# Turning the rows of seven experts by DMA in a two-layer network with routed experts

## The chip, the cores and the metric

One core of a Trainium2 chip runs the whole program in one launch. The metric is the device time of that launch in microseconds. Engines are called as the profile calls them: PE (TensorE, matrix multiply), DVE (VectorE), ACT (ScalarE), POOL (GpSimd) and SP (SyncE, which here only issues transfers). Each takes its own instructions in order; they meet in semaphores. A transfer raises its semaphore by 16 when it has landed.

## The reference

The input is 2 sequences of 1024 tokens with 256 channels. Two residual layers follow: a gated recurrence and a feed-forward block with quantised weights, then an attention with decaying sums and a block of eight experts. Only the last block is touched. Cut to that:

```python
probs = softmax(xr @ Wg); gate_vals, expert_idx = top_k(probs, 2)
# each expert takes at most C slots; the kernel has 640
dispatched = xr[dispatch_mask.reshape(-1) % S].reshape(E, C, d)   # 8 x 640 x 256
h = relu(einsum('ecd,edf->ecf', dispatched, w1))                  # d = 256, f = 1024
expert_out = einsum('ecf,efd->ecd', h, w2)
out = weighted sum of each token's two expert rows
```

## The kernel before

Values that must keep single precision are carried as two half-precision parts, a rounded one (H) and the rest (L), and a product is three matmuls (H by H, H by L, L by H). The rows that go into the experts are stored in memory (`xrows`) in that form: 256 H values, 256 L values and a few tags (token number, first expert, two weights), 520 half-precision numbers a row.

For each expert there are CAP = 640 slots, taken as ST = 5 blocks of 128. `gather` (POOL, line 559) fetches the rows of a block by a list of indices into XD, with one slot on each partition; XD has two halves, one for even and one for odd experts. A matmul wants the channels on the partitions, so each block must be turned: it consists of 2C = 4 squares of 128 x 128 (two halves of the channels, H and L). `turn_rows` (PE, line 1354) turns the four squares by matmuls with the identity into a PSUM bank, and `rows_turned` (ACT, line 936) copies the bank into XDT, which has two halves as well.

An expert on PE has two parts. In the f stretch, eight tiles f of the 1024 hidden channels are made, each in two halves u of 320 slots: six matmuls into one of four PSUM banks. ACT writes relu as FH (line 943), DVE the rest as FL (line 1902), and PE may use a bank again when DVE has read it. In the tiles f = 3 to 7, PE turns one block of the next expert after the two halves. In the second part, five blocks of 128 slots take 24 matmuls each; ACT scales the result into YS (line 952), and POOL adds the rows to the output by an indirect transfer (`send`, line 575).

The weights of an expert come through one staging buffer for each matrix. SP loads them (`load_weights`, lines 431 and 434, 1 MB each) once POOL has finished with the buffer. DVE rounds them at the end of an expert's f stretch (line 1913), for the next expert, and POOL makes the L part (line 566). The order on POOL is written out: the split for expert e+1, the gathers for e+2, the sends of e. Before the gathers, POOL waits until PE has turned the rows of e, which lie in the same half of XD. SP's queue holds nothing but the weight loads in this stage, and PE, ACT and DVE run the experts in loops in pairs.

Of the kernel before, what the change touches and what calls it, by code (L numbers as in the profile page):

```python
# [7 lines left out]
F32 = mybir.dt.float32  # L8
F16 = mybir.dt.float16
# [6 lines left out]
P = 128  # L16
# [18 lines left out]
ST = CAP // P  # L35
CW = CAP // 2
ROW = 2 * D + 8
TAG_TOKEN, TAG_FIRST, TAG_GATE = D, D + 1, D + 2
WIN = 32
LEVELS = [1, 2, 4, 8, 16, 32, 64]  # L40
# [103 lines left out]
def build(nc, x, consts, small, b1row, inT, memT, w0T, w1T, gateT, upT, downT, sdown, wqkv, wout, wg, w1, w2, out):  # L144
# [8 lines left out]
    with ctx:  # L153
        xrows = nc.dram_tensor("xrows", [1 + B * L, ROW // 2], F32, kind="Internal").ap()


        X = sb("X", [P, NT, D])
        K = sb("K", [P, K_END])
        SM = sb("SM", [P, S_END])
# [30 lines left out]

        ARENA = 33660
        arena = sb("arena", [P, ARENA])

        class Cut:
            def __init__(self, at=0):
# [87 lines left out]
        W2H = cut([2, FM, D], F16)  # L285
        W2L = cut([2, FM, D], F16)
        assert cut.at <= b_end
        XD = cut([2, ST, ROW], F16)
        XD32 = XD.rearrange("p a s r -> p (a s r)").bitcast(F32).rearrange("p (a s r) -> p a s r", a=2, r=ROW // 2)
        XDT = cut([2, 2 * C, CAP], F16)  # L290
        FH = cut([FM, CAP], F16)
        FL = cut([FM, CAP], F16)
# [67 lines left out]
        w1_high, w2_high = sem("w1_high"), sem("w2_high")  # L360
        u0_ready, scores_read, offset_ready = sem("u0_ready"), sem("scores_read"), sem("offset_ready")
        wide_placed, windows_ready, a_rest = sem("wide_placed"), sem("windows_ready"), sem("a_rest")
        xd_ps, xd_ready, didx_ready, f_ps, fh_ready, fl_ready, y_ps, y_ready, y_sent = (
            sem("xd_ps"), sem("xd_ready"), sem("didx_ready"), sem("f_ps"), sem("fh_ready"), sem("fl_ready"),
            sem("y_ps"), sem("y_ready"), sem("y_sent"))
# [31 lines left out]
        @block.sync  # L397
        def _(sp):
            xv = x.rearrange("b (j p) d -> p (b j) d", p=P)
            sp.dma_start(K[:, :], consts).then_inc(consts_in, 16)  # L400
            sp.dma_start(SM[:, :], small).then_inc(small_in, 16)
            for n in range(NG):
                t0 = a_tiles(n)[0]
                sp.dma_start(X[:, t0:t0 + CH, :], xv[:, t0:t0 + CH, :]).then_inc(x_in[n], 16)
            for dst, src in ((inT_s, inT), (memT_s, memT), (w0T_s, w0T)):
                sp.dma_start(dst[:, :, :], src.rearrange("(c p) n -> p c n", p=P)).then_inc(att_in, 16)
            sp.dma_start(w1T_s[:, :], w1T).then_inc(att_in, 16)
            sp.dma_start(b1_s[:, :], b1row).then_inc(att_in, 16)
            sp.dma_start(sdown_s[:, :], sdown).then_inc(rest_in, 16)
            sp.dma_start(wg_s[:, :, :], wg.rearrange("(c p) n -> p c n", p=P)).then_inc(rest_in, 16)  # L410

            for n, w in enumerate((gateT, upT, downT, wqkv, wout)):
                cols = w.shape[0] // P * w.shape[1]
                dst = WST[:, 0:cols]
                if n < 3:
                    dst = dst.bitcast(I32)
                if n:
                    sp.wait_ge(stage_used, n)
                sp.dma_start(dst.rearrange("p (c n) -> p c n", n=w.shape[1]),
                             w.rearrange("(c p) n -> p c n", p=P)).then_inc(stage_in, 16)  # L420

            sp.wait_ge(zeros_ready, 1)
            sp.dma_start(xrows[0:1, :], ZR[0:1, 0:ROW // 2]).then_inc(rows_stored, 16)
            for i in range(ST):
                sp.dma_start(out[B * L + i * P:B * L + (i + 1) * P, :], ZR[:, 0:D]).then_inc(stored, 16)

            sp.wait_ge(x2_ready, NT)
            def load_weights(e, first):
                if not first:
                    sp.wait_ge(w1_split, e)  # L430
                sp.dma_start(W1S, w1[bass.ds(e, 1), :, :].rearrange("e (c p) f -> p (e c) f", p=P)).then_inc(w1_in, 16)
                if not first:
                    sp.wait_ge(w2_split, e)
                sp.dma_start(W2S, w2[bass.ds(e, 1), :, :].rearrange("e (f p) d -> p (e f) d", p=P)).then_inc(w2_in, 16)

            load_weights(0, True)

            def store_rows(n):

                ts = slice(n * GT, (n + 1) * GT)  # L440
                dst = xrows[1 + n * G:1 + (n + 1) * G, :].rearrange("(t p) r -> p t r", p=P)
                sp.wait_ge(r_rows, n + 1)
                sp.dma_start(dst[:, :, 0:TAG_TOKEN], ROWS32[:, ts, 0:TAG_TOKEN]).then_inc(rows_stored, 16)
                sp.wait_ge(tags_ready, n + 1)
                sp.dma_start(dst[:, :, TAG_TOKEN:ROW // 2], ROWS32[:, ts, TAG_TOKEN:ROW // 2]).then_inc(rows_stored, 16)

            for n in range(NG):
                sp.wait_ge(x3_ready, GT * (n + 1))
                sp.dma_start(out[n * G:(n + 1) * G, :].rearrange("(t p) d -> p t d", p=P), X[:, GT * n:GT * n + GT, :])\
                  .then_inc(stored, 16)  # L450
                store_rows(n)
            sp.wait_ge(xd_in[0][ST - 1], 16)
            load_weights(1, False)
            with sp.Fori(1, E // 2) as i:
                for par in range(2):
                    load_weights(i * 2 + par, False)

        @block.gpsimd
        def _(pool):
# [93 lines left out]
            def gather(e):  # L553

                if e >= 2:
                    pool.wait_ge(xd_ps, (e - 1) * ST)
                    pool.wait_ge(didx_ready, e - 1)
                for s in range(ST):
                    nc.gpsimd.indirect_dma_start(XD32[:, e % 2, s], None, xrows,  # L559
                                                 bass.IndirectOffsetOnAxis(TABLE[:, e, s:s + 1].bitcast(U32), 0))\  # L560
                      .then_inc(xd_in[e % 2][s], 16)

# [28 lines left out]
        def _(act):  # L591
# [347 lines left out]
            def expert(e, par, first, last):  # L939
                for f in range(FM):  # L940
                    for u in range(2):
                        act.wait_ge(f_ps, e * (2 * FM) + 2 * f + u + 1)
                        a(nc.scalar.activation(FH[:, f, u * CW:(u + 1) * CW], PS[2 + 2 * (f % 2) + u][:, 0:CW], ACT.Relu),  # L943
                          fh_ready)
                    if f >= FM - ST and not last:
                        rows_turned(e + 1, 1 - par, f - (FM - ST))
                if not first:
                    act.wait_ge(y_sent, e * (16 * ST))
                act.wait_ge(didx_ready, e + 1)
                for s in range(ST):  # L950
                    act.wait_ge(y_ps, e * ST + s + 1)
                    a(nc.scalar.activation(YS[:, s, :], PS[6 + s % 2][:, 0:D], ACT.Copy, scale=GW[:, s:s + 1]), y_ready)  # L952
# [10 lines left out]
        def _(pe):  # L963
# [393 lines left out]
            def expert(e, par, pair, last, first=False):  # L1357
                pe.wait_ge(w1_split, e + 1)
                for f in range(FM):
                    fs = slice(f * P, (f + 1) * P)  # L1360
                    if f >= 2:
                        pe.wait_ge(fl_ready, e * (2 * FM) + 2 * (f - 1))
                    for u in range(2):
                        if first and f == 0 and u:
                            turn_rows(0, 0, 0, 3)
                            turn_rows(0, 0, 0, 4)
                        o = PS[2 + 2 * (f % 2) + u][:, 0:CW]
                        us = slice(u * CW, (u + 1) * CW)
                        if f == 0:
                            pe.wait_ge(xd_ready, e * ST + -(-(u + 1) * CW // P))  # L1370
                        for c in range(C):
                            ins = parts(o, (W1H[:, par, c, fs], W1L[:, par, c, fs]),
                                        (XDT[:, par, c, us], XDT[:, par, C + c, us]), HALVES3, c == 0, c == C - 1)
                        ins.then_inc(f_ps, 1)
                    if f >= FM - ST and not last:
                        turn_rows(e + 1, 1 - par, pair + par, f - (FM - ST))
                pe.wait_ge(w2_split, e + 1)
                for s in range(ST):
                    if s >= 2:
                        pe.wait_ge(y_ready, e * ST + s - 1)  # L1380
                    o = PS[6 + s % 2][:, 0:D]
                    ss = slice(s * P, (s + 1) * P)
                    for f in range(FM):
                        if s == 0:
                            pe.wait_ge(fl_ready, e * (2 * FM) + 2 * (f + 1))
                        ins = parts(o, (FH[:, f, ss], FL[:, f, ss]), (W2H[:, par, f, :], W2L[:, par, f, :]), HALVES3,
                                    f == 0, f == FM - 1)
                    ins.then_inc(y_ps, 1)
# [575 lines left out]
```

## Time and profile before

| | us |
|---|---|
| median of 3 runs | 569.46 |
| lowest, highest | 564.52, 569.69 |
| profiled execution | 569.68 |
| its span, first to last instruction | 567.8 |

| engine | busy us | share of the span |
|---|---|---|
| PE (matmul) | 491.3 | 87% |
| PEld (weight load) | 333.3 | 59% |
| DVE | 341.0 | 60% |
| ACT | 268.8 | 47% |
| POOL | 242.4 | 43% |

Mean clock granted to PE: 0.923 of full speed. The experts begin at about 340 us and end on PE at about 558 us. The times in the profile are those of one execution and count from its first instruction. A matmul's bar overlaps the bar of the one before it, so what PE needs for a piece of work is read from the distance between two points, not from the sum of bars. Where a row ends in square brackets, these hold the idle time of the engine before it and what ended it. "SPq" is SP issuing a transfer; the transfer itself runs later on the 16 DMA engines.

### The profile page before, as it was taken

The numbers are of one execution on the slowest core, as the hardware profiler recorded it, in microseconds if no ns is written. First come the engines' busy times: TensorE is split into PE (matmuls) and PEld (weight loads), VectorE is DVE, ScalarE is ACT, GpSimd is POOL, SyncE is SP. The second block draws the span as 40 slices with busy tenths as digits, with TensorE's granted clock in tenths as the row PEclk, the third lists the DMA queues.
The fourth block names the chain that finished last, engine by engine and source line by source line (L and its number), as shares of the span: only waits on it lengthen the run. The fifth ranks groups of instructions, "written<-read, shape, count | busy, mean of one in ns | idle before, by whom it ended". The sixth has DMA issues, their size and how long they took to land.

```text
span 567.8 us, 10418 instructions
## 1 busy us (share of the span) xinstructions
PE 491.3 (87%) x4094; PEld 333.3 (59%) x4094; DVE 341.0 (60%) x823; ACT 268.8 (47%) x511; POOL 242.4 (43%) x168
## 2 busy tenths in 40 slices
PE   0778999799898899896954779999999999999993
PEld 0522556564444446444524647878787878888882
DVE  4996888855669679678896815251616152524320
ACT  1699474215475474470556525262625253535330
POOL 4100003041342242433023061778696978787823
PEclk9995999899899999897887568999999999999997
DMA  8000011120000000000902244374645545464323
GB/s 279 6 1 1 3 52 58 58 66 1 1 1 1 1 0 2 1 1 0 298 1 74 77 84 159 102 140 134 112 162 81 185 57 193 48 192 51 37 23 35
DMA packets 30927, 39.42 MB, mean 69 GB/s; under 512 B 4515, under 2 KB 26661, under 8 KB 30885
## 3 DMA queue, kind: packets, MB, share of 16 engines
q1 hardware_dynamic: 23204, 28.26, 15.2%
q0 software_dynamic: 7680, 10.57, 12.0%
q8 instruction: 29, 0.48, 0.3%
q14 instruction: 14, 0.11, 0.1%
HBM read 28.70 MB, written 10.13 MB: 68 GB/s over the span
## 4 chain that ended last, share of the span: by engine, by line
PE 65%; DVE 18%; ACT 8%; issue 4%; POOL 2%; DMA 2%; SPq 0%; DVEq 0%; POOLq 0%
PE psum L965 60%; DVE arena L1661 2%; PE psum L1354 1%; PE psum L1165 1%; DVE XNB L394 1%; DMA X<-in_x 1%; DVE st L1413 1%; DVE arena L1675 1%; DVE arena L1678 1%; PE psum L993 1%; DMA arena<-xrows,arena 1%; DVE arena L1658 1%; POOL arena L521 1%; DVE arena L1720 1%; POOL arena L559 1%
## 5 line engine op out<-in xcount | busy, mean ns | idle before, releaser
L965 PE MATMUL psum<-arena 128*128 128x256 f16 (+6 forms) x2680 | 252.5, 261 | 5.6 <-issue 2.3
L965 PEld LDWEIGHTS psum<-arena 128*128 128x128 f16 (+5 forms) x2680 | 189.5, 103 | 57.7 <-issue 12.2
L1902 DVE SCALAR_TENSOR_TENSOR arena<-psum,arena 128x320 f16<-128x320 f32 x128 | 62.8, 491 | 121.3 <-ACT arena L943 121.0
L943 ACT ACTIVATE arena<-psum 128x320 f16<-128x320 f32 x128 | 56.0, 437 | 42.8 <-PE psum L965 39.3
L566 POOL TENSOR_TENSOR arena<-arena 128x2048 f16<-128x2048 f32 x14 | 63.0, 4517 | 30.1 <-DVE arena L1913 30.1
L575 POOL DMA_INDIRECT out<-arena x40 | 62.8, 1570 | 24.3 <-ACT arena L952 13.8
L952 ACT ACTIVATE arena<-psum,arena 128x256 f32<-128x256 f32 x40 | 18.9, 474 | 84.4 <-PE psum L965 84.4
L559 POOL DMA_INDIRECT arena<-xrows,arena x40 | 40.7, 1017 | 26.1 <-DVE arena L1879 15.1
L506 POOL TENSOR_TENSOR arena<-arena 128x512 f16<-128x512 f32 (+1 forms) x24 | 28.0, 1171 | 47.3 <-ACT arena L811 47.3
L514 POOL TENSOR_TENSOR arena<-arena 128x512 f32<-128x512 f32 x8 | 12.8, 1606 | 57.6 <-DVE arena L1675 57.6
L965 PE MATMUL psum<-downQ,arena 128*128 128x256 f16 x192 | 30.5, 312 | 7.1 <-DVE X L1714 4.5
L491 POOL TENSOR_TENSOR arena<-arena 128x512 f32<-128x512 f32 x2 | 2.8, 1400 | 70.9 <-ACT arena L676 70.9
L965 PEld LDWEIGHTS psum<-downQ,arena 128*128 128x128 f16 x192 | 18.4, 108 | 19.5 <-issue 6.0
L936 ACT COPY arena<-psum 128x512 f16<-128x512 f16 x40 | 23.2, 581 | 13.2 <-PE psum L1354 13.1
L1641 DVE SCALAR_TENSOR_TENSOR arena<-psum,SM,arena 128x512 f32<-128x512 f32 (+1 forms) x24 | 17.6, 746 | 15.5 <-ACT arena L805 13.5
L805 ACT ACTIVATE arena<-psum,SM 128x512 f32<-128x512 f32 (+1 forms) x24 | 16.1, 685 | 18.9 <-PE psum L965 18.9
L604 ACT ACTIVATE lnv<-mv,K 128x4 f32<-128x4 f32 x16 | 4.7, 295 | 39.2 <-DVE mv L1408 38.9
L965 PE MATMUL psum<-w1H 128*128 128x256 f16 x135 | 22.0, 319 | 0.0
L1004 PE MATMUL psum<-K,arena 128*128 128x128 f32 x32 | 6.9, 397 | 16.9 <-DMA b_s<-in_b1row 13.9
L965 PE MATMUL psum<-outH,arena 128*128 128x256 f16 x64 | 15.0, 330 | 7.1 <-POOL arena L521 3.8
L965 PE MATMUL psum<-arena,K 128*128 128x512 f32 x20 | 13.4, 778 | 8.6 <-ACT arena L687 4.5
L965 PE MATMUL psum<-xhB,gateQ 128*128 128x512 f16 (+1 forms) x48 | 18.4, 383 | 1.9 <-DVE arena L1641 1.8
(227 smaller groups left out, 842.6 us busy)
## 6 DMA issues: line engine op xcount, KB each, us to landing
arena<-in_w SPq DMA_DIRECT2D x16, 1024.0 KB, 4.9
X<-in_x SPq DMA_DIRECT2D x4, 512.0 KB, 7.5
out<-X SPq DMA_DIRECT2D x4, 512.0 KB, 6.4
xrows<-arena SPq DMA_DIRECT2D x4, 512.0 KB
WST<-in_downT SPq DMA_DIRECT2D x1, 768.0 KB, 5.4
WST<-in_wqkv SPq DMA_DIRECT2D x1, 768.0 KB, 5.7
WST<-in_gateT SPq DMA_DIRECT2D x1, 704.0 KB, 5.9
WST<-in_upT SPq DMA_DIRECT2D x1, 704.0 KB, 4.3
```

Source lines behind the costliest of these rows:

```text
L506: g(nc.gpsimd.tensor_tensor(hL[0:rows, m, :], HF[0:rows, m, :], hH[0:rows, m, :], ALU.subtract), hl_ready)
L514: g(nc.gpsimd.tensor_tensor(OF[:, c], PQ[:, c], KVS[:, c], ALU.mult), of0_ready)
L559: nc.gpsimd.indirect_dma_start(XD32[:, e % 2, s], None, xrows, bass.IndirectOffsetOnAxis(TABLE[:, e, s:s + 1].bitcast(U32), 0))\
L566: g(nc.gpsimd.tensor_tensor(lo[:, par], stage, hi[:, par], ALU.subtract), done)
L575: nc.gpsimd.indirect_dma_start(out, bass.IndirectOffsetOnAxis(DIDX[:, e, s:s + 1].bitcast(U32), 0), YS[:, s, :], None, compute_op=ALU.add) ...
L805: a(nc.scalar.activation(SGt[0:rows, m % 2, :], PS[2 + m % 2][0:rows, :], ACT.Silu, scale=SM[0:rows, S_SG + m:S_SG + m + 1]), silu_ready)
L936: a(nc.scalar.copy(XDT[:, par, :, s * P:(s + 1) * P], PS[s % 2][:, 0:C * P].bitcast(F16).rearrange("p (q n) -> p q n", n=P)), xd_ready)
L943: a(nc.scalar.activation(FH[:, f, u * CW:(u + 1) * CW], PS[2 + 2 * (f % 2) + u][:, 0:CW], ACT.Relu), fh_ready)
L952: a(nc.scalar.activation(YS[:, s, :], PS[6 + s % 2][:, 0:D], ACT.Copy, scale=GW[:, s:s + 1]), y_ready)
L965: return nc.tensor.matmul(o, l, r, start=start, stop=stop)
L1641: v(V.scalar_tensor_tensor(HF[0:r, m, :], PS[4 + m % 2][0:r, :], SM[0:r, S_SU + m:S_SU + m + 1], SGt[0:r, m % 2, :], ALU.mult, ALU.mult), ...
L1902: v(V.scalar_tensor_tensor(FL[:, f, us], PS[2 + 2 * (f % 2) + u][:, 0:CW], 0.0, FH[:, f, us], ALU.max, ALU.subtract), fl_ready)
```

## The change

The blocks of experts 1 to 7 are turned by transfers that SP issues, one for each square of 128 x 128, from XD straight into XDT: 4 for a block, 20 for an expert, 140 in all. PE no longer calls `turn_rows` and ACT no longer calls `rows_turned` for these experts; expert 0 keeps both. PE waits for all 20 transfers of an expert (semaphore `xd_turned`) before the first group of its f stretch. On SP the 20 stand behind the two weight loads of the same expert and in front of those of the next; each block waits for its gather, and the first also until PE has finished the f stretch of the expert two before. POOL waits for `xd_turned` in place of `xd_ps` before it gathers into a half of XD again (from expert 3 on). SP's loop is written out. Rows in XD stand 528 numbers apart instead of 520, and the arena is the first buffer in SBUF.

```diff
+XROW = 2 * D + 16
...
-        XD = cut([2, ST, ROW], F16)
-        XD32 = XD.rearrange("p a s r -> p (a s r)").bitcast(F32).rearrange("p (a s r) -> p a s r", a=2, r=ROW // 2)
+        XD = cut([2, ST, XROW], F16)
+        XD32 = XD.rearrange("p a s r -> p (a s r)").bitcast(F32).rearrange("p (a s r) -> p a s r", a=2, r=XROW // 2)
...
             load_weights(1, False)
-            with sp.Fori(1, E // 2) as i:
-                for par in range(2):
-                    load_weights(i * 2 + par, False)
+
+            def turn_by_dma(e, par, pair):
+
+                for s in range(ST):
+                    sp.wait_ge(xd_in[par][s], (pair + 1) * 16)
+                    if s == 0:
+                        sp.wait_ge(f_ps, (e - 1) * (2 * FM))
+                    for q in range(2 * C):
+                        sp.dma_start(XDT[:, par, q, s * P:(s + 1) * P], XD[:, par, s, q * P:(q + 1) * P], transpose=True)\
+                          .then_inc(xd_turned[par], 16)
+
+            turn_by_dma(1, 1, 0)
+            for e in range(2, E):
+                load_weights(e, False)
+                turn_by_dma(e, e % 2, e // 2)
...
-                    pool.wait_ge(xd_ps, (e - 1) * ST)
+                    if e == 2:
+                        pool.wait_ge(xd_ps, ST)
+                    else:
+                        pool.wait_ge(xd_turned[e % 2], (e // 2 - 1 + e % 2) * (ST * 2 * C * 16))
                     pool.wait_ge(didx_ready, e - 1)
                 for s in range(ST):
-                    nc.gpsimd.indirect_dma_start(XD32[:, e % 2, s], None, xrows,
+                    nc.gpsimd.indirect_dma_start(XD32[:, e % 2, s, 0:ROW // 2], None, xrows,
...
-                    if f >= FM - ST and not last:
-                        rows_turned(e + 1, 1 - par, f - (FM - ST))
...
                         if f == 0:
-                            pe.wait_ge(xd_ready, e * ST + -(-(u + 1) * CW // P))
+                            if first:
+                                pe.wait_ge(xd_ready, -(-(u + 1) * CW // P))
+                            elif u == 0:
+                                pe.wait_ge(xd_turned[par], (pair + par) * (ST * 2 * C * 16))
...
-                    if f >= FM - ST and not last:
-                        turn_rows(e + 1, 1 - par, pair + par, f - (FM - ST))
```

## Rows read from the trace of the kernel before

**Rows 1.** The page, part 1: busy us, share of the span, instructions.
```profile
PE 491.3 (87%) x4094; PEld 333.3 (59%) x4094; DVE 341.0 (60%) x823; ACT 268.8 (47%) x511; POOL 242.4 (43%) x168
```

**Rows 2.** The chain of waits in order of time: start us, us, what.
```profile
437.03 19.62 PE psum L965 x168
...
518.80 39.25 PE psum L965 x336
```

**Rows 3.** Order of time, f stretch: start us, us, engine line op [idle <-releaser].
```profile
426.98 0.44 ACT L943 ACTIVATE arena<-psum 128x320 f16<-128x320 f32 x1 [0.38 <-PE psum L965]
...
427.80 0.44 ACT L943 ACTIVATE arena<-psum 128x320 f16<-128x320 f32 x1 [0.38 <-PE psum L965]
...
429.23 0.39 PE L1354 MATMUL psum<-ident_s,arena 128*128 128x128 f16 x4
...
429.43 0.44 ACT L943 ACTIVATE arena<-psum 128x320 f16<-128x320 f32 x1 [0.38 <-PE psum L965]
...
429.76 0.58 ACT L936 COPY arena<-psum 128x512 f16<-128x512 f16 x1
...
436.84 0.44 ACT L943 ACTIVATE arena<-psum 128x320 f16<-128x320 f32 x1 [0.38 <-PE psum L965]
```

**Rows 4.** Order of time, first and last evictions of experts and output copies.
```profile
369.21 0.44 ACT L943 ACTIVATE arena<-psum 128x320 f16<-128x320 f32 x1 [0.34 <-PE psum L965]
...
439.69 0.47 ACT L952 ACTIVATE arena<-psum,arena 128x256 f32<-128x256 f32 x1 [1.93 <-PE psum L965]
442.31 0.47 ACT L952 ACTIVATE arena<-psum,arena 128x256 f32<-128x256 f32 x1 [2.15 <-PE psum L965]
...
450.98 0.44 ACT L943 ACTIVATE arena<-psum 128x320 f16<-128x320 f32 x1 [0.34 <-PE psum L965]
```

**Rows 5.** Order of time, DVE, POOL and SP's queue between two f stretches.
```profile
437.72 2.35 DVE L1913 CAST arena<-arena 128x2048 f16<-128x2048 f32 x2
439.02 9.00 POOL L566 TENSOR_TENSOR arena<-arena 128x2048 f16<-128x2048 f32 x2 [2.64 <-DVE arena L1913]
...
444.16 0.37 SPq L431 DMA_DIRECT2D arena<-in_w  x1
...
448.05 0.37 SPq L434 DMA_DIRECT2D arena<-in_w  x1
448.18 1.01 POOL L559 DMA_INDIRECT arena<-xrows,arena  x1 [0.16 <-issue]
...
453.31 0.96 POOL L559 DMA_INDIRECT arena<-xrows,arena  x1 [0.30 <-issue]
...
462.08 1.55 POOL L575 DMA_INDIRECT out<-arena  x1 [0.30 <-issue]
```

**Rows 6.** DMA issues: out<-in, engine, op, xcount, KB each, median us to landing.
```profile
arena<-in_w SPq DMA_DIRECT2D x16, 1024.0 KB, 4.9
...
out<-ZR SPq DMA_DIRECT2D x5, 128.0 KB, 2.2
arena<-xrows,arena POOLq DMA_INDIRECT x40, 4.0
out<-arena POOLq DMA_INDIRECT x40, 3.8
```

**Rows 7.** Order of time, SP's second load for expert 1.
```profile
341.04 0.37 SPq L434 DMA_DIRECT2D arena<-in_w  x1
```

**Rows 8.** Stretches: us, busy us of PE, PEld, DVE, ACT, POOL, PEclk, DMA, GB/s.
```profile
336.00:340.00 4.00, 3.15 (x17) 1.64 (x16) 1.28 (x1) 1.56 (x4) 3.09 (x4) 0.50 0.73 137
340.00:344.00 4.00, 4.00 (x17) 2.31 (x18) 2.72 (x9) 1.11 (x3) 2.78 (x2) 0.55 0.93 353
344.00:347.00 3.00, 3.00 (x24) 2.16 (x23) 1.81 (x4) 1.47 (x4) 0.00 (x0) 1.00 0.93 317
...
450.00:477.00 27.00, 27.00 (x236) 22.03 (x234) 10.74 (x23) 11.74 (x26) 21.45 (x13) 1.00 0.52 125
```

More of the change, by code:

```diff
@@ L154, in build @@
         xrows = nc.dram_tensor("xrows", [1 + B * L, ROW // 2], F32, kind="Internal").ap()
+        ARENA = 33660
+        arena = sb("arena", [P, ARENA])
         X = sb("X", [P, NT, D])
@@ L189, in build @@
         WST = sb("WST", [P, C * 3 * D])
-        ARENA = 33660
-        arena = sb("arena", [P, ARENA])
         class Cut:
@@ L362, in build @@
         wide_placed, windows_ready, a_rest = sem("wide_placed"), sem("windows_ready"), sem("a_rest")
+        xd_turned = [sem("xd_turned_even"), sem("xd_turned_odd")]
         xd_ps, xd_ready, didx_ready, f_ps, fh_ready, fl_ready, y_ps, y_ready, y_sent = (
@@ L430, in load_weights @@
                     sp.wait_ge(w1_split, e)
-                sp.dma_start(W1S, w1[bass.ds(e, 1), :, :].rearrange("e (c p) f -> p (e c) f", p=P)).then_inc(w1_in, 16)
+                sp.dma_start(W1S, w1[e:e + 1, :, :].rearrange("e (c p) f -> p (e c) f", p=P)).then_inc(w1_in, 16)
                 if not first:
                     sp.wait_ge(w2_split, e)
-                sp.dma_start(W2S, w2[bass.ds(e, 1), :, :].rearrange("e (f p) d -> p (e f) d", p=P)).then_inc(w2_in, 16)
+                sp.dma_start(W2S, w2[e:e + 1, :, :].rearrange("e (f p) d -> p (e f) d", p=P)).then_inc(w2_in, 16)
             load_weights(0, True)
```

## The prediction

> **What bounds the kernel now.** I read the page first: TensorE is busy in 87% of the span, no other engine in more than 60% [rows 1]. That is an average over stages, so the chain of waits comes next. From 340 us to 558 us, where the eight experts run, it stays on TensorE in unbroken pieces [rows 2]: in this stage what TensorE no longer has to do is time gained, as long as nothing else comes late. The order of time inside one expert gives the prices. ScalarE evicts each group of six first-layer matmuls as it ends, so the pitch of its evictions is TensorE's pace. Without turning work three pitches take 429.43 - 426.98 = 2.45 us, 0.817 us a group or 1.63 us for a tile f of two groups; with one set of four transposes in every f, four tiles take 436.84 - 429.43 = 7.41 us, 1.85 us each [rows 3]. A set therefore costs TensorE 0.219 us, not the 0.39 us of its bar, which overlaps its neighbours. The second layer goes at 2.62 us a block of 128 rows, 13.10 us for five; the first evictions of experts 1 and 4 stand 450.98 - 369.21 = 81.77 us apart, 27.26 us an expert [rows 4]. The pieces add up: 16 x 0.817 + 13.10 = 26.17, and 27.26 - 26.17 = 1.09 is five sets.
>
> **What the change takes away.** Expert 0 keeps its turning on TensorE; seven experts lose five sets each, 35 x 0.219 = 7.7 us off TensorE. ScalarE loses 35 copies of 0.58 us, worth nothing by themselves: between its evictions it waits for TensorE [rows 3]. The freed pace holds: with the transposes gone VectorE must return a PSUM pair within one f of 1.63 us, and the four pitches of 0.817 us in rows 3 ran like that without a longer wait. If all turned rows come in time, the span of 567.8 us becomes 560.1 and the profiled execution's 569.7 us becomes 562.0. That execution stands 0.2 us above the median of 569.46, so the sum carries over.
>
> **What it adds: a chain on SP's queue.** Call the expert whose last eviction is at 436.84 e. VectorE then rounds the weights of e+1, GpSimd splits them for 9.00 us from 439.02, SP loads those of e+2 at 444.16 and 448.05, and GpSimd gathers the rows of e+2 from 448.18 to 454.3 [rows 5], each gather landing 4.0 us after issue [rows 6]. The first block is there at 452.2. Before, TensorE turned these blocks in passing. Now SP issues 20 turning transfers behind the two loads, four as each block lands, and TensorE waits for all 20 before the first group of e+2. At the freed pace that group has its eviction at 450.98 + 26.17 = 477.15 and starts 0.8 us earlier, at 476.3. With T for one turned block and 2.2 us for the last to land (what a store of 128 KB on this queue takes [rows 6]), all is hidden while 452.2 + 20T + 2.2 < 476.3, that is while T < 1.1 us.
>
> No row shows a turning transfer. Below, T is bounded by the 0.37 us that SP needs to issue any transfer [rows 5]; above, by blocks that go one after another, each landing before the next, 2.2 us. A whole block moved row by row does have a near row: the gather, 128 rows for one instruction, comes every (453.31 - 448.18)/4 = 1.28 us [rows 5]. A transposed block too is cut into pieces row by row, which the 0.37 us transfer of long rows is not; so I take T = 1.28 us, 25.6 us an expert, past the limit of 1.1.
>
> The Trainium skill (VectorE: DVE Perf Modes, the section on the three transpose paths) gives 1309 ns for a 128x128 two-byte block on the DMA path against 390 ns on TensorE, a rule that speaks against this change. By it T would be 1.31 us, and the sum below about 601 us, an estimate from that page.
>
> The second question is whether the weights of 2 MB, ahead in the same queue, hold the transposes up. With 25.6 us of turning SP reaches the loads late, and they land 4.9 us after issue [rows 6]. I take it that a block cannot land before the weights ahead of it: then each expert costs SP 0.37 + 0.37 + 4.9 + 25.6 = 31.2 us, more than TensorE's 26.17, and SP sets the pace. Bounds: if blocks pass the weights, the pace comes from the rival below (28.1 us); if the loads follow each other in full, 31.2 + 4.9 = 36.1 us.
>
> **The sum.** The second load for expert 1 is issued at 341.04 [rows 7]; + 4.9 + 25.6 + 0.8 gives expert 1's first eviction at 372.3 (before: 369.21). Six paces later expert 7 starts at 372.3 + 6 x 31.2 = 559.5, where it started at 369.21 + 6 x 27.26 = 532.8. The rest, expert 7 itself and the last rows sent, is unchanged: + 26.7 us, 569.7 + 26.7 = 596.4, **596 us**.
>
> **Moved waits and small edits, costed at nothing.** The load for e+2 is queued behind the turning of e+1: it moves from 444.16 to as late as about the start of e+1, but is wanted only after that expert's f stretch of 13 us, and lands in 4.9 us. GpSimd's gather waits for transposes of two experts earlier, long done. The write of turned rows waits for the f stretch of two experts earlier, over at 436.84. Rows padded by 16 bytes, the arena first in SBUF and SP's loop written out change no transfer's size or order. The last send of e is issued at 462.08 and lands 3.8 us later, at 465.9 [rows 5, 6]; ScalarE's next output copy would come at 439.69 + 26.17 = 465.9 [rows 4]. That margin is gone at the faster pace, but TensorE wants the bank only two blocks later, 5.2 us of cover. If TensorE idles 5 us an expert, its clock may fall: after the waits for expert 0's rows it was granted 0.50 of 2.4 GHz, its lower level, from 336 to 340, 0.55 from 340 to 344, and all of it from 344 [rows 8]. At half clock for some 4 us a start would be 2 us longer; SP's pace of 31.2 us covers that in every expert but the last.
>
> **Rivals.** (1) *Hidden transfers, faster.* T stays under 1.1 us because the queue runs transfers beside each other, as the gather does (4.0 us to land, one every 1.28 us). At 0.37 us the 20 take 7.4 us and end near 462, 14 us early; even at 1.0 us nothing shows. For it: SP issues only two transfers in 27 us, and the DMA engines are busy for 0.52 of the time [rows 8]. Against it: the nearest row is past the limit. It gives 562.0 us, and decides below T = 1.1 us. The Trainium skill (Advanced Engine Details and Errata, X-Bar Transpose (TRN2)) says that such transfers are as fast as ordinary ones, which would lead here; no row of this trace shows it.
>
> (2) *Serial, but not behind the weights.* The 20 take 25.6 us from the first landed block, whatever the loads do. Then the first eviction of e+2 is at 452.2 + 25.6 + 2.2 + 0.8 = 480.8, 44.0 us after e's last one; with 12.25 us (15 pitches) from an expert's first eviction to its last, two paces are 56.2 us, 28.1 each. Expert 1 begins at 341.4 + 25.6 + 2.2 + 0.8 = 370.0, expert 7 three times two paces on, at 538.6: + 5.8 us, 575.5 us. It is what the forecast becomes if issue alone is serial.
>
> (3) *Each block lands before the next.* T = 2.2: pace 0.74 + 4.9 + 44 = 49.6 us, expert 1 at 390.7, expert 7 at 688.3, + 155.5 us, 725 us. Against it: loads of a megabyte already overlap on this queue's engines with gathers.
>
> (4) *Gain given back.* Transposes hidden, but the DMA engines, already busy from 450 on [rows 8], delay gathers and sends by some microseconds a pair of experts: 565 to 571 us.
>
> **How the numbers follow.** Forecast 0.36, (1) 0.33, (2) 0.15, (3) 0.06, (4) 0.07, other losses 0.03. The likeliest is 596 us, and its own range goes from (2), 575, to the pace of 36.1 us, 372.3 + 6 x 36.1 = 588.9, + 56.1, 626. The range for 8 in 10 must take in (1), so it goes from 560 to 618 us: outside lie (3), the top of the forecast's own range and a little below (1). One per cent, 5.7 us, is about what a measurement of this kernel can tell from no change. Faster by more: (1), 0.33. Within: (4) and half of (2), which lies on that line, 0.15. Slower: the forecast, (3), the rest and the other half of (2), 0.52.
>
> **What would show it.** In the changed profile the evictions of an f stretch should keep a 0.82 us pitch to the end, whatever the total; otherwise the 7.7 us are wrong. The forecast is right if TensorE idles some 5 us before each expert's first group, released by a turning transfer, if SP's 20 issues or their landings stand 1.2 to 1.3 us apart and if the first lands only after the weights. Issues 0.4 to 1.0 us apart with TensorE unbroken mean (1); idle time of 2 us with blocks landing before the weights means (2).

## The result and the profile after

The changed kernel takes 589.65 us in the median of 5 runs (582.70 to 596.95), the kernel before 568.26 us beside it. Some executions of a kernel run in a slower state, two of these five (593.98 and 596.95 us) among them, so every ratio in this document compares fast runs alone. By that ratio the changed kernel takes 1.031 times as long, with a 95% interval from 1.025 to 1.037. The forecast was 596 us, slower, in a range from 560 to 618. The profiled execution took 582.70 us, 13.0 us more than the one of before.

The page of the changed kernel, its span, busy times and chain of waits:

```profile
span 580.7 us, 10181 instructions
...
PE 487.4 (84%) x3954; PEld 325.8 (56%) x3954; DVE 340.2 (59%) x823; ACT 252.2 (43%) x476; POOL 242.4 (42%) x168
...
PE 37%; SPq 23%; DVE 18%; ACT 8%; issue 5%; DMA 4%; POOL 4%; DVEq 0%; POOLq 0%
```

TensorE has less to do than in [rows 1], and yet the kernel is longer; what is new in the chain is SP's queue with 23%. The order of time on TensorE (start us, us, instructions in an unbroken piece, and in brackets the idle time before it) shows where it waits. Each of these pieces is one expert:

```profile
368.95 27.98 PE L980 MATMUL psum<-arena 128*128 128x320 f16 x216 [4.18 <-DMA arena<-arena]
399.66 27.99 PE L980 MATMUL psum<-arena 128*128 128x320 f16 x216 [2.73 <-DMA arena<-arena]
429.08 26.31 PE L980 MATMUL psum<-arena 128*128 128x320 f16 x216 [1.43 <-DMA arena<-arena]
456.90 26.31 PE L980 MATMUL psum<-arena 128*128 128x320 f16 x216 [1.51 <-DMA arena<-arena]
484.65 26.32 PE L980 MATMUL psum<-arena 128*128 128x320 f16 x216 [1.44 <-DMA arena<-arena]
512.42 26.36 PE L980 MATMUL psum<-arena 128*128 128x320 f16 x216 [1.45 <-DMA arena<-arena]
543.12 27.98 PE L980 MATMUL psum<-arena 128*128 128x320 f16 x216 [4.34 <-DMA arena<-arena]
```

Where [rows 2] has unbroken pieces, there is now a wait for a turning transfer before each of the experts 1 to 7, 17.1 us together. The starts are 27.8 to 30.7 us apart, 29.0 on average, against 27.26 before. Three pieces last 1.67 us longer than the other four. Their waits were 2.73 us or more, and the stretches of the trace (columns as in [rows 8]) show the clock behind one long and one short wait:

```profile
371.00:374.00 3.00, 3.00 (x17) 1.92 (x16) 1.85 (x8) 0.87 (x2) 2.45 (x2) 0.72 0.96 265
...
429.00:432.00 3.00, 2.92 (x22) 2.12 (x23) 1.10 (x4) 1.14 (x3) 2.35 (x3) 1.00 0.93 335
```

After 4.18 us of idling TensorE's granted clock was 0.72, a mean over time at 1.2 and at 2.4 GHz, and it got through 17 matmuls in 3 us; after 1.43 us it kept the whole clock. The account of the 13.0 us: 17.1 of waiting and 3 x 1.67 = 5.0 of lower clock, less 7.7 of turning work, 0.7 since expert 0 began earlier, and 1.9 since it ran at full clock from 340 us on, where [rows 8] has 0.55. That makes 11.8; the other 1.2 us are 0.14 us an expert by which the pieces exceed the 26.17 us of the prediction, and rounding.

What TensorE waits for is SP. Its queue in order of time, around expert 4, 5 and 6:

```profile
428.88 26.59 SPq L464 DMA_TRANSPOSE arena<-arena  x20
455.52 0.58 SPq L433 DMA_DIRECT2D arena<-in_w  x1
456.14 0.47 SPq L436 DMA_DIRECT2D arena<-in_w  x1
456.71 26.79 SPq L464 DMA_TRANSPOSE arena<-arena  x20
483.55 0.58 SPq L433 DMA_DIRECT2D arena<-in_w  x1
484.17 0.47 SPq L436 DMA_DIRECT2D arena<-in_w  x1
```

In this stretch it has no gap: 26.7 us for 20 transposes, 1.1 us for two loads, 27.8 us. The first transpose goes out as soon as the second load is issued (456.14 + 0.47, then 456.71), before that load lands, which takes 7.4 us or more. Over the whole stage the queue waits for gathered rows only twice (us in total, times, longest):

```profile
SPq L464 <- DMA arena<-xrows,arena: 1.0, 2, 0.6
```

The chain of waits cuts the 20 into single holds (start us, us), of which these are around expert 2's eighth, and the last landing:

```profile
376.35 1.25 SPq L464
377.60 0.04 issue
377.64 1.24 SPq L464
378.88 0.06 issue
378.94 3.06 SPq L464
382.00 0.05 issue
382.05 1.23 SPq L464
...
397.25 2.36 DMA arena<-arena
```

A hold of 1.24 us and 0.04 us to the next: 1.28 us a square. A few holds are longer, up to 3.1 us; the last transfer landed 2.36 us after its issue.

The data of the first squares are late all the same. A square is moved in 128 packets of 256 bytes (17,920 in all), a load of weights in packets of 1 and 4 KB. Behind the loads issued at 367.01 and 367.63 us the trace has these packets, from 371 to 374 us and from 377 to 380 us:

```profile
DMA packets 415, 0.80 MB, mean 265 GB/s; under 512 B 32, under 2 KB 284, under 8 KB 415
...
DMA packets 905, 0.54 MB, mean 181 GB/s; under 512 B 482, under 2 KB 904, under 8 KB 904
```

The small packets come in number only as the loads run out, more than 8 us after SP began to issue the squares at 368.21 us.

### The profile page after: what moved, and what is told of

Read it like the earlier page. It is cut to its first block, busy times and chain, and to the rows that moved or that the text cites. A ratio compares the mean times of both kernels' runs of the same rounds, so it can differ in the third digit from the quotient of the medians.

```text
span 580.7 us, 10181 instructions
## 1 busy us (share of the span) xinstructions
PE 487.4 (84%) x3954; PEld 325.8 (56%) x3954; DVE 340.2 (59%) x823; ACT 252.2 (43%) x476; POOL 242.4 (42%) x168
## 4 chain that ended last, share of the span: by engine, by line
PE 37%; SPq 23%; DVE 18%; ACT 8%; issue 5%; DMA 4%; POOL 4%; DVEq 0%; POOLq 0%
PE psum L980 35%; SPq L464 23%; DMA arena<-xrows,arena 2%; DVE arena L1677 2%; POOL arena L583 1%; PE psum L1180 1%; DMA arena<-arena 1%; DVE XNB L396 1%; DMA X<-in_x 1%; DVE st L1429 1%; DVE arena L1691 1%; DVE arena L1694 1%; PE psum L1008 1%; DVE arena L1674 1%; POOL arena L535 1%
## 5 line engine op out<-in xcount | busy, mean ns | idle before, releaser
L980 PE MATMUL psum<-arena 128*128 128x256 f16 (+6 forms) x2680 | 252.1, 263 | 22.2 <-DMA arena<-arena 17.1
L980 PEld LDWEIGHTS psum<-arena 128*128 128x128 f16 (+5 forms) x2680 | 191.8, 104 | 81.0 <-issue 22.8
L980 PE MATMUL psum<-outH,arena 128*128 128x256 f16 x64 | 16.4, 353 | 7.1 <-POOL arena L535 3.8
L980 PE MATMUL psum<-xhC,qkvH 128*128 128x512 f16 x48 | 18.3, 381 | 1.8 <-DVE arena L1674 1.0
```

The costliest lines, as they stand in the source:

```text
L980: return nc.tensor.matmul(o, l, r, start=start, stop=stop)
```

## The experiments

Each of the first runs changes one thing; the last four set two loops against each other. The theory: each turning instruction holds SP's queue for 1.28 us, whatever it moves. The rivals: the time goes with the data on the DMA engines, or with the weights that stand ahead in the queue.

**One transfer for a block.** The four squares of a block are turned by one instruction.

```diff
-                    for q in range(2 * C):
-                        sp.dma_start(XDT[:, par, q, s * P:(s + 1) * P], XD[:, par, s, q * P:(q + 1) * P], transpose=True)
+                    sp.dma_start(XDT[:, par, :, s * P:(s + 1) * P], XD[:, par, s, 0:2 * C * P], transpose=True)
```

> One transfer turns the four squares of a block at once (128 x 512), so an expert has 5 turning transfers in place of 20. My theory, that SP's queue is held some 1.28 us by each turning instruction, whatever it moves: 5 x 1.28 + 1.1 us for the two loads = 7.5 us an expert, wholly hidden, TensorE at 26.2 us an expert without idle time, 560 to 563 us against 568 to 570 of the kernel before (ratio 0.985 to 0.99). Rival, that the time goes with the data or its packets: each transfer 4 x 1.28 = 5.1 us, the pace stays at 27.8 us, 583 to 590 us.

560.34 us beside 566.16 of before, ratio 0.989 (0.985 to 0.993). The line that issues (duration ns min/median/max, span of time, waits):

```profile
L463 SPq DMA_TRANSPOSE arena<-arena x35: 1188/1269/2477, 341.9 to 506.6; - x35
```

TensorE in order of time:

```profile
340.68 208.48 PE L979 MATMUL psum<-arena 128*128 128x320 f16 x1722 [0.74 <-ACT arena L952]
```

Four times the data, and the hold is 1.27 us. With 5 x 1.28 us an expert SP has time to spare, TensorE runs through all eight experts in one piece, and the gain that the turning work was worth appears. This version is faster than both kernels, by 1.1% than the one before.

**Two transfers for a square.** The same bytes in 40 instructions an expert.

```diff
-                        sp.dma_start(XDT[:, par, q, s * P:(s + 1) * P], XD[:, par, s, q * P:(q + 1) * P], transpose=True)
+                        for h in range(2):
+                            hs = slice(64 * h, 64 * (h + 1))
+                            sp.dma_start(XDT[:, par, q, s * P + 64 * h:s * P + 64 * (h + 1)], XD[hs, par, s, q * P:(q + 1) * P], transpose=True)
```

> As the changed kernel, but each square is turned in two transfers of 64 rows, 40 for an expert; the same bytes and packets. My theory (SP's queue is held for each instruction, whatever it moves): 40 x 1.28 + 1.1 = 52.3 us an expert, expert 1 at about 393 us and expert 7 six paces later at 707, which is 164 us later than in the changed kernel: 735 to 765 us. Rival (the hold goes with the rows moved): each hold 0.65 us, the same time as the changed kernel, 580 to 592 us.

750.09 us, ratio 1.320 (1.307 to 1.332). The issuing line:

```profile
L466 SPq DMA_TRANSPOSE arena<-arena x280: 1089/1228/2297, 342.3 to 709.9; - x140
```

TensorE in order of time, the first pieces of experts 1 and 7:

```profile
395.40 28.96 PE L982 MATMUL psum<-arena 128*128 128x320 f16 x216 [29.06 <-DMA arena<-arena]
...
712.39 29.18 PE L982 MATMUL psum<-arena 128*128 128x320 f16 x216 [24.62 <-DMA arena<-arena]
```

Half the rows, the same hold. The pace is (712.39 - 395.40)/6 = 52.8 us against 40 x 1.28 + 1.1 = 52.3. From 64 rows of 128 columns to 128 of 512, eight times the data, the hold is the same, so it goes with the instruction; a hold that goes with rows or packets is out.

**Four blocks of five by transfers, the fifth by TensorE.**

```diff
-                for s in range(ST):                     # SP: turn_by_dma
+                for s in range(ST - 1):
...
+                    if f == FM - 1 and not last:        # and ACT's copy likewise
+                        ins = nc.tensor.transpose(o[:, q * P:(q + 1) * P], XD[:, 1 - par, 4, q * P:(q + 1) * P], ident16)
```

> Four of the five blocks of an expert are turned by transfers (16), the fifth by TensorE and ScalarE as before. My theory (the 20 issues on SP's queue set the pace of 27.8 us): 16 x 1.28 + 1.1 = 21.6 us, below TensorE's 26.2 + 0.2; idle before an expert falls from 1.4 us to 0 to 1 us, 28 x 0.219 = 6.1 us gained, 562 to 567 us. Rival (turning transfers slow everything that uses the DMA engines): four fifths of the loss remain, 579 us or more.

567.34 us, ratio 1.000 (0.997 to 1.004), just above the 562 to 567 us that were expected, and with none of the 6.1 us in the ratio. Its runs go from 561.66 to 569.28; the profiled one, 562.19, has three waits left, 3.8 us together (who waited for whom: us in total, times, longest):

```profile
PE psum L985 <- DMA arena<-arena: 3.8, 3, 1.5
```

Against the 0.989 that 6.1 us of gain alone would give, 1.1% is lost, where the changed kernel loses some 4% against its own gain: about a quarter of the loss is left, not four fifths, so it does not go with the load on the DMA engines. The three experts that TensorE waits for in this trace each have a hold of 1.87 to 2.42 us among their 16, but expert 3 has one of 2.07 us and no wait. Why the median keeps nothing of the gain is open.

**Transfers that nobody needs.** TensorE turns all rows as before; SP issues the 140 transfers into a dead tile.

```diff
-                        sp.dma_start(XDT[:, par, q, s * P:(s + 1) * P], XD[:, par, s, q * P:(q + 1) * P], transpose=True)
+                        sp.dma_start(DUM[:, par, q, s * P:(s + 1) * P], XD[:, par, s, q * P:(q + 1) * P], transpose=True)
...
+                    if f >= FM - ST and not last:       # and ACT's copies
+                        turn_rows(e + 1, 1 - par, pair + par, f - (FM - ST))
```

> TensorE and ScalarE turn all rows as before; SP issues the same 140 turning transfers, but they write into a tile that nobody reads and nobody waits for, except GpSimd before it gathers into a half of XD again. My theory (the loss is TensorE's wait for SP's queue): the same time as before within 1%, 565 to 574 us, with SP's holds still 1.2 to 1.3 us. Rival (the DMA engines' load from 18,000 packets of 256 bytes delays weights, gathers and sends): 576 us or more.

574.56 us, ratio 1.012 (1.008 to 1.017): between the two. Who waited for whom on VectorE, ScalarE and TensorE:

```profile
DVE arena L1935 <- DMA arena<-in_w: 7.0, 3, 3.3
...
ACT arena L974 <- DMA out<-arena: 22.7, 5, 6.0
...
PE psum L987 <- ACT arena L974: 4.6, 3, 2.0
```

VectorE waits for weights, which it does in no expert of the kernel before: the loads stand behind transposes in a full queue. The delay runs on through GpSimd's sends to ScalarE's output copies and to TensorE. That was a reading, and the next run tests it.

**The same with the loads issued by ScalarE.**

```diff
+                    if e + 2 < E and s == 1:            # ACT, after an output copy; W2S after s == 3
+                        act.wait_ge(w1_split, e + 2)
+                        act.dma_start(W1S, w1[e + 2:e + 3, :, :].rearrange("e (c p) f -> p (e c) f", p=P)).then_inc(w1_in, 16)
```

SP no longer issues these loads, and ScalarE's loop over the experts is written out.

> As the kernel with 140 unused turning transfers, but the weight loads of experts 2 to 7 are issued by ScalarE, so that they no longer stand behind the transfers in SP's queue. If that kernel lost its 1.2% because its loads came late, nothing is left of the loss: 0.995 to 1.005 of the kernel before, and VectorE no longer waits for weights. If the transfers' load on the DMA engines costs the time, the ratio stays at 1.01 to 1.02.

567.10 us, ratio 1.003 (0.999 to 1.007), and TensorE waits for nothing among the experts. With the loads out of SP's queue, 140 transposes on the DMA engines cost nothing that this run can tell from noise, at most 0.7% by the interval. VectorE waits for no weights any more, nor ScalarE for landed sends. The 1.2% came from the loads behind the transposes in the queue.

**Hardly any weights.**

```diff
-                sp.dma_start(W1S, w1[e:e + 1, :, :].rearrange(...)).then_inc(w1_in, 16)
+                n = FF if e < 2 else 8                  # and W2S likewise
+                sp.dma_start(W1S[:, :, 0:n], w1[e:e + 1, :, 0:n].rearrange(...)).then_inc(w1_in, 16)
```

> As the changed kernel, but from expert 2 on each weight load moves only 8 of 1024 or of 256 columns, so that experts 2 to 7 compute with other weights. My forecast's step (a block cannot land before the 2 MB ahead of it, and SP waits for that, 4.9 us an expert) would give a pace of 26.3 us and 570 us or less. The rival that the trace of the changed kernel suggests (SP's queue runs ahead of the data and is held by each instruction alone): pace 26.7 to 27.8 us, with fewer of the long holds of 1.5 to 3 us, 576 to 583 us.

578.43 us, ratio 1.022 (1.018 to 1.027). TensorE in order of time, the first matmuls of experts 1 and 7:

```profile
367.57 53.88 PE L982 MATMUL psum<-arena 128*128 128x320 f16 x432 [4.29 <-DMA arena<-arena]
...
539.79 26.30 PE L982 MATMUL psum<-arena 128*128 128x320 f16 x216 [3.51 <-DMA arena<-arena]
```

The pace is (539.79 - 367.57)/6 = 28.7 us, 0.3 us below the 29.0 of the changed kernel, not 4.9. Pieces of 432 matmuls show that TensorE now waits before every second expert, which is what a chain over two experts looks like, and SP waits for gathered rows, 7.1 us in total where it was 1.0. So this run alone does not decide about the 4.9 us: rival (2) puts the chain over two experts at 28.1 us an expert whatever the weights cost. What decides is SP's queue in the changed kernel, which issues the squares right behind the loads.

**Which loop binds.** Four kernels ran on one chip: the changed one again, the loads by ScalarE (the edit above), the gather ahead of the split, and both.

```diff
+                if e + 2 < E:
+                    gather(e + 2)
                 if e + 1 < E:
                     split(e + 1, (e + 1) % 2)
-                if e + 2 < E:
-                    gather(e + 2)
```

> The changed kernel once more, as it is, beside the next three on the same chip. Both theories: as before, 583 to 592 us, first matmuls of experts 27.8 to 30.7 us apart.

583.75 us, 1.031 (1.021 to 1.041) times the kernel before. In its trace the first matmuls of experts are 26.5 to 32.0 us apart, a wider spread than expected.

> As the changed kernel, but the weight loads of experts 2 to 7 are issued by ScalarE, after its second and fourth output copy, so that SP's queue holds turning transfers alone. Theory A (SP's queue is full: 20 x 1.28 + 1.1 for the loads + long holds sets the pace): the pace falls by 1.1 us or more, six times, 574 to 580 us. Theory B (the chain from the f stretch of two experts before binds: rounding, 9.0 us of splitting, the gather's 4.0 us, then 20 holds: 56.2 us for two experts): the pace stays at 28 to 29 us, within 1% of the changed kernel.

598.10 us, ratio 1.054 (1.046 to 1.062): slower than the changed kernel, which neither theory had. TensorE in order of time:

```profile
433.98 54.78 PE L985 MATMUL psum<-arena 128*128 128x320 f16 x432 [9.62 <-DMA arena<-arena]
495.96 54.52 PE L985 MATMUL psum<-arena 128*128 128x320 f16 x432 [7.20 <-DMA arena<-arena]
```

A wait before every second expert, 62.0 us for two: the chain of theory B, longer than its 56.2 us. SP's queue is not full; it waits for gathers, 29.3 us in total (us, times, longest):

```profile
SPq L464 <- DMA arena<-xrows,arena: 29.3, 5, 10.1
```

Two of the missing pieces show in the trace. After 9.62 us of idling the clock is 0.50 from 434 to 438 us, the f stretch is longer, and the gather that hangs on its end later. And SP gets its first block 6.0 us after the gather's issue (460.88 to 466.88) in place of 4.0, with both loads of 1 MB issued at 456.74 and 460.77 on the same DMA engines.

> As the changed kernel, but GpSimd gathers the rows of e+2 before it splits the weights of e+1, so that they land some 9 us earlier. Theory A (SP's queue is full): loads and holds still fill it, pace 27.0 to 28.5 us, no more than 1% faster than the changed kernel. Theory B (the chain through the gather binds): the chain falls by 9 us for two experts, and the pace comes down to SP's own 20 x 1.28 + 1.1 = 26.7 us plus long holds; 573 to 580 us.

579.76 us, ratio 1.017 (1.009 to 1.025). That is below the 1.031 of the changed kernel, but the two intervals overlap, so this run alone shows no sure gain. In microseconds the median fits both theories, 0.7% under the changed kernel and inside B's 573 to 580: it does not decide between them.

> Both at once: the loads issued by ScalarE and the gather ahead of the split. If A and B each bind in turn, only now does the pace come down to the 20 holds of 1.28 us = 25.6 us plus long holds of 0.5 to 1 us, which is TensorE's own 26.2 us: idle time under 1 us an expert, 562 to 570 us. If something else on the DMA engines holds the transposes, the pace stays above 27 us and the time above 575 us.

570.24 us, ratio 1.003 (0.998 to 1.008), just above the 562 to 570 us that were expected. TensorE:

```profile
374.46 184.94 PE L985 MATMUL psum<-arena 128*128 128x320 f16 x1512 [7.28 <-DMA arena<-arena]
```

Seven experts in one piece: 20 holds keep up with TensorE as soon as the queue holds nothing else and the rows come early. What is lost is 7.28 us before expert 1, whose last square was issued at 367.69 us and landed 6.6 us later, beside ScalarE's first loads. Taken together the four ratios show two loops. Each edit gains clearly once the other is made: the gather first takes 1.054 to 1.003, the loads by ScalarE take 1.017 to 1.003. Alone, one loses and the other shows no sure gain. So neither loop alone explains the changed kernel.

## Why the prediction was right, and where it was not

- **What bounds, and the freed pace.** Right. In the changed kernel the 16 evictions of an f stretch start from 457.93 to 470.15 us, 0.815 us apart where [rows 3] gave 0.817 (those rows hold three such pitches, where the prediction once says four). The kernel with one transfer for a block shows the gain itself, 0.989.
- **T = 1.28 us.** The size was right, 1.28 us from issue to issue, and with it the limit of 1.1 us that it passes. The reason for it was wrong: the price of the gather was taken because a square is cut into rows, but 64 rows or 512 columns cost the same 1.2 to 1.3 us. That the gather's pitch gave the right number was luck.
- **Weights ahead in the queue, 4.9 us an expert.** This step missed. The first squares do land behind the weights, as the two packet counts of the result show, 32 small packets and then 482. But SP does not wait for that; it issues the next squares meanwhile. Counted over the first six holds after each pair of loads, the excess over 1.24 us was 0.05 to 3.0 us, 1.1 on average and not 4.9; over all 20 it was 2.0. The loads, 20 x 1.28, that excess and 0.2 us of waiting for gathers make 1.1 + 25.6 + 2.0 + 0.2 = 28.9, against a measured pace of 29.0 and a forecast of 31.2 us. TensorE idled 2.4 us an expert on average, not some 5. With thin loads the excess of the first six is gone.
- **The rival (2), serial and not behind the weights,** had the better mechanism: 28.1 us from a chain over two experts. It lacked that SP's own queue is just as full, 26.7 + 1.1 = 27.8 us, so that shortening one of the two helps little or not at all (1.017 and 1.054 times the kernel before, where the changed kernel has 1.031), and both together bring it down to 1.003.
- **The clock.** Right: the starts behind waits of 2.7 us and more cost 1.67 us where 2 us were expected. The first two such pieces are followed by a wait all the same, so only the last one's is surely paid.
- **Margins.** The last send does come too late at the faster pace, as worked out: in the kernel with one transfer for a block ScalarE waits six times for landed sends, 15.8 us, and TensorE, two blocks behind, not once. That the loads come late was costed at nothing, and held there; the kernel with unused transposes, whose TensorE runs a little slower, shows that it was close.
- **The number.** Expert 7's first eviction comes at 544.71 us, 14.8 us before the 559.5 of the sum: six paces of 29.0 in place of 31.2 us are 13 of them. The profiled execution, 582.70 us, lies 13.7 us under the forecast and 7.2 over rival (2), as the pace lies between 28.1 and 31.2. The direction was given a chance of 0.52 and the range was wide enough to hold a gain, so that both came true says little for the step that missed.
- **The price of a square, by page and by trace.** The Trainium skill (VectorE: DVE Perf Modes, the three transpose paths) gives 1309 ns for a square by DMA. The trace agrees, 1.28 us from issue to issue with one square an instruction; the run with one transfer for a block adds that four squares in one instruction hold the queue 1.27 us. The Trainium skill (Advanced Engine Details and Errata, X-Bar Transpose (TRN2)) says that such transfers are as fast as ordinary ones. On the issuing queue the trace differs: a square holds it 1.23 us, a load of 1 MB 0.37 us [rows 5].

## What to carry to other kernels

Work moved off the critical engine to a transfer was free here only while the queue that issues it had time: count the instructions on it, multiply by the hold of one, and set that beside the pace of the stage. Here the cure was not to turn less by DMA but to turn more with each instruction, 35 in place of 140. When two loops are within a microsecond of each other, shorten both before judging either.

## What the runs showed of the hardware

- A turning transfer held SP's queue 1.23 us for 64 x 128, 1.23 us for 128 x 128 and 1.27 us for 128 x 512 two-byte values; a plain load of 1 MB held it 0.37 us in the kernel before, and 0.47 to 0.58 us between the transposes of the changed kernel.
- All seven holds over 1.4 us in the kernel with thin loads overlap a 16 KB packet of the instruction queue, at 352.4, 374.8, 388.8, 405.9, 418.6, 441.4 and 527.0 us; so do all eight in the kernel with two transfers for a square. That they meet is seen; why a hold then lasts 0.5 to 1.1 us longer was not tried.
- Idling for 4.2 us before an expert lowered TensorE's clock for the next stretch, 1.4 us did not (the two stretches of the result, with a mean of 0.72 from 371 to 374 us and 1.00 from 429 to 432 us).
